# Graph hops on Trainium2: weighting before one-hots, and each piece of VectorE's work released by one gather's landing

**Trace summary.** The page is one execution under the profiler, slowest core; times in us unless marked ns, Lnnn a source line. Parts: engine busy times, 40 slices in busy tenths (PEclk is TensorE's granted clock), DMA queues, the critical chain, the costliest instruction groups (busy, mean ns, idle before and its releaser), DMA issues.

```text
span 6675.6 us, 87627 instructions
## 1 busy us (share of the span) xinstructions
PE 4131.0 (62%) x19868; PEld 3666.4 (55%) x19869; DVE 3540.6 (53%) x7015; ACT 423.1 (6%) x1409; POOL 4040.5 (61%) x4073
## 2 busy tenths in 40 slices
PE   2755655616778888865555545555544555555899
PEld 1444544515668888854454434554543455443899
DVE  6765656687855555435555525555534555544211
ACT  0111111110000000000000000000000000001000
POOL 0577767701057777767777767777776777774000
PEclk9655555558955555556656655556655655666999
DMA  2345566505632222222222222222222222232576
GB/s 55 108 140 146 147 158 144 149 14 149 179 83 77 76 76 76 72 61 77 76 76 76 78 57 75 76 77 77 76 64 70 76 76 76 78 72 77 206 268 233
DMA packets 538438, 671.65 MB, mean 101 GB/s; under 512 B 102388, under 2 KB 423419, under 8 KB 528412
## 3 DMA queue, kind: packets, MB, share of 16 engines
q0 software_dynamic: 143008, 320.73, 18.4%
q1 hardware_dynamic: 391970, 345.94, 17.3%
q10 hardware_dynamic: 3418, 4.48, 0.2%
HBM read 511.17 MB, written 160.80 MB: 101 GB/s over the span
## 4 chain that ended last, share of the span: by engine, by line
POOL 43%; issue 29%; PE 12%; DVE 7%; DMA 6%; SPq 1%; ACT 1%; DVEq 0%; POOLq 0%; ACTq 0%; PEldq 0%; PEld 0%
POOL U L675 43%; PE ps L1093 6%; PE ps L880 3%; DMA U<-edge_fe 2%; DMA U<-tab_f,stage 2%; DMA U<-tab_he,stage 1%; DVE U L1194 1%; DVE U L1495 1%; DVE U L1467 1%; DVE U L1113 1%; PE ps L956 1%; SPq L582 0%; DMA edge_fe<-U 0%; PE ps L869 0%; DMA tab_f<-U 0%
## 5 line engine op out<-in xcount | busy, mean ns | idle before, releaser
L675 POOL DMA_INDIRECT U<-tab_f,stage x3224 | 3159.8, 980 | 1356.2 <-issue 964.1
L880 PE MATMUL ps<-U 128*125 128x128 f32 x8160 | 2065.4, 409 | 1159.2 <-DVE U L1194 1157.4
L880 PEld LDWEIGHTS ps<-U 128*125 128x125 f32 x8160 | 1674.6, 292 | 1320.6 <-issue 1303.7
L1137 DVE TENSOR_TENSOR U<-dloc,iota_p 128x500 f32<-128x500 f32 x1225 | 840.4, 686 | 2040.9 <-DMA U<-tab_f,stage 1982.8
L675 POOL DMA_INDIRECT U<-tab_he,stage x806 | 838.5, 1040 | 430.5 <-issue 244.4
L869 PE MATMUL ps<-gap 128*128 128x125 f32 x2816 | 706.9, 430 | 393.1 <-DVE gap L1167 393.1
L869 PEld LDWEIGHTS ps<-gap 128*128 128x128 f32 x2816 | 631.1, 329 | 465.8 <-issue 465.8
L1194 DVE TENSOR_TENSOR U<-U,ex_it 128x512 f32<-128x512 f32 x1020 | 705.2, 691 | 0.0
L1167 DVE SCALAR_TENSOR_TENSOR gap<-gap,U,ps 128x125 f32<-128x125 f32 x1408 | 484.1, 344 | 154.0 <-DVE gap L1167 78.5
L877 PEld LDWEIGHTS ps<-w_it,U 128*125 128x125 f32 x1632 | 435.4, 327 | 200.9 <-issue 196.4
L981 PE MATMUL ps<-U 125*128 x1632 | 422.4, 441 | 181.6 <-ACT U L775 179.8
(11 more groups left out here) (237 smaller groups left out, 2091.3 us busy)
## 6 DMA issues: line engine op xcount, KB each, us to landing
adj<-gap SPq DMA_DIRECT2D x1408, 64.0 KB
edge_fe<-U SPq DMA_DIRECT2D x204, 256.0 KB, 2.7
U<-edge_fe SPq DMA_DIRECT2D x204, 256.0 KB, 3.0
U<-tab_f,stage POOLq DMA_INDIRECT x3224
ex_it<-adj SPq DMA_DIRECT2D x30, 1600.0 KB, 6.2
U<-adj SPq DMA_DIRECT2D x30, 1600.0 KB, 6.2
fe_a<-adj SPq DMA_DIRECT2D x15, 1600.0 KB, 6.2
U<-tab_he,stage POOLq DMA_INDIRECT x806
```

The costliest lines, as they stand in the source:

```text
L675: pool.indirect_dma_start(to[:, k, j, :], None, table, bass.IndirectOffsetOnAxis(ap=stage[:, k, j:j + 1], axis=0)).then_inc(got[k], 16)
L880: mm = nc.tensor.matmul(ps[0:BN, bass.ds(b * F, F)], hot[:, k, j, :], ga[:, k, j, :], start=False, stop=False, skip_group_check=True)
L1137: return v.tensor_tensor(to[:, (k + ahead) % SLOTS], dloc[:, bass.ds(item_of(r, k, ahead), G)].unsqueeze(2).to_broadcast([P, G, BN]), iota ...
```

**Starting point.**

- median of 3 runs: 6683.14 us (6679.89 to 6690.22)
- profiled execution: 6677.35 us
- its span: 6675.6 us
- POOL busy: 4040.5 us, 4073 instructions
- PE, PEld busy: 4131.0 and 3666.4 us
- DVE busy: 3540.6 us, 7015 instructions
- ACT busy: 423.1 us
- DMA: 671.65 MB, 101 GB/s in the mean

**Reference program.**

```python
for _ in range(HOP):                       # 5
    msg = f[src] * a[:, :, None]           # gather a row per edge, weight it per head
    agg = jax.ops.segment_sum(msg, dst, num_segments=n)
    f = (1.0 - ALPHA) * agg + ALPHA * feat0
```

**Patch.** In hops 1 to 4 the order of VectorE's work and its waits are written anew; the first hop keeps its order in a function of its own.

- The first gather of a group now counts on `got_first[k]`, the second on `got_second[k]`, the others stay on `got[k]`. `got_at` and the new `led_at` give the counts.
- For each group VectorE waits for all three, weights the rows, then waits until the next group's first gather has landed and makes the next group's one-hots. After them come, for even k, the sums of the step whose matmuls ran ahead of group k, and for odd k, once the next group's second gather has landed, the factors of the next step.
- Ahead of a hop's loop stand the first group's one-hots and the first step's factors.
- The counts that TensorE waits for are the same: two for each group.

```diff
@@ got_at
+            each = G if s == 0 else G - 2
+            before = 0 if s == 0 else G * ITERS + (G - 2) * ITERS * (s - 1)
             if k < SLOTS - 1:
-                return r * (16 * G) + 16 * G * (ITERS * s + 1)
+                return r * (16 * each) + 16 * (before + each)
...
+        def led_at(s, r):
+            return r * 16 + 16 * (ITERS * (s - 1) + 1)
@@ gather_pass
+                            landed = got if table is tab_he else (got_first, got_second, got, got)[j]
                             pool.indirect_dma_start(
                                 to[:, k, j, :], None, table,
-                                bass.IndirectOffsetOnAxis(ap=stage[:, k, j:j + 1], axis=0)).then_inc(got[k], 16)
+                                bass.IndirectOffsetOnAxis(ap=stage[:, k, j:j + 1], axis=0)).then_inc(landed[k], 16)
@@ message_pass
-                for r0, r1 in cut(0, 1, FULL_ITERS, BUILD_ITERS, ITERS) if s else cut(0, ITERS):
-                    if s and r0 == BUILD_ITERS:
-                        build_sums(s, BUILD_ITERS - 1, BSLOTS - 1)
-                    message_groups(s, r0, r1, s > 0 and r0 < BUILD_ITERS)
+                if s == 0:
+                    first_hop()
+                else:
+                    onehots(hot, 0, 0).then_inc(msgs_ready, 1)
+                    build_factors(s, 0, 0)
+                    for r0, r1 in cut(0, FULL_ITERS, BUILD_ITERS - 1, BUILD_ITERS, ITERS - 1, ITERS):
+                        message_groups(s, r0, r1)
@@ message_groups
-                        if building and k % 2 == 0:
-                            build_factors(s, r, k // 2)
-                            if k or r0:
-                                build_sums(s, r if k else r - 1, (k // 2 - 1) % BSLOTS)
-                        if s == 0:
-                            dve.wait_ge(loaded[k], r * 16 + 16)
-                        else:
-                            dve.wait_ge(got[k], got_at(s, r, k, r0))
-                        onehots(hot, r, k).then_inc(msgs_ready, 1)
...
-                        v.tensor_tensor(rows_, rows_, by, ALU.mult).then_inc(msgs_ready, 1)
+                        dve.wait_ge(got_first[k], led_at(s, r))
+                        dve.wait_ge(got_second[k], led_at(s, r))
+                        dve.wait_ge(got[k], got_at(s, r, k, r0))
+                        weigh(r, k)
+                        if k < SLOTS - 1 or r1 < ITERS:
+                            r_, k_ = (r, k + 1) if k < SLOTS - 1 else (r + 1, 0)
+                            dve.wait_ge(groups_done, r * SLOTS + (s * GROUPS + k + 2))
+                            dve.wait_ge(got_first[k_], led_at(s, r_))
+                            onehots(hot, r, k, 1).then_inc(msgs_ready, 1)
+                        if r0 < BUILD_ITERS and k % 2 == 0:
+                            build_sums(s, r, k // 2)
+                        elif r0 < BUILD_ITERS and (k < SLOTS - 1 or r1 < BUILD_ITERS):
+                            dve.wait_ge(got_second[k_], led_at(s, r_))
+                            build_factors(s, r_, k_ // 2)
```

More of the change, by code:

```diff
@@ L368, in gnn_stack @@
         got = [sem(f"got{k}") for k in range(SLOTS)]
+        got_first = [sem(f"got_first{k}") for k in range(SLOTS)]
+        got_second = [sem(f"got_second{k}") for k in range(SLOTS)]
         zeros_set = sem("zeros_set")
@@ L413, in got_at @@
         def got_at(s, r, k, r0):
+            each = G if s == 0 else G - 2
+            before = 0 if s == 0 else G * ITERS + (G - 2) * ITERS * (s - 1)
             if k < SLOTS - 1:
-                return r * (16 * G) + 16 * G * (ITERS * s + 1)
+                return r * (16 * each) + 16 * (before + each)
             skipped = PAD_ITEMS * s
             if r0 < FULL_ITERS:
-                return r * (16 * G) + 16 * (G * (ITERS * s + 1) - skipped)
-            return r * (16 * (G - 1)) + 16 * (G * ITERS * s - skipped + FULL_ITERS + G - 1)
+                return r * (16 * each) + 16 * (before + each - skipped)
+            return r * (16 * (each - 1)) + 16 * (before - skipped + FULL_ITERS + each - 1)
+        def led_at(s, r):
+            return r * 16 + 16 * (ITERS * (s - 1) + 1)
         def cut(*at):
@@ L1175, in build_sums, with weigh, first_hop @@
                 dve.wait_ge(acc_ready, r * BSLOTS + (steps_before(s) + u + 2))
-            def message_groups(s, r0, r1, building):
+            def weigh(r, k):
+                rows_ = ga[:, k].rearrange("p g (h d) -> p (g h) d", h=HEADS)
+                by = ex_it[:, bass.ds(item_of(r, k), G), :].rearrange("p g h -> p (g h)").unsqueeze(2).to_broadcast(
+                    [P, G * HEADS, HD])
+                v.tensor_tensor(rows_, rows_, by, ALU.mult).then_inc(msgs_ready, 1)
+            def first_hop():
+                with dve.Fori(0, ITERS) as r:
+                    for k in range(SLOTS):
+                        dve.wait_ge(loaded[k], r * 16 + 16)
+                        onehots(hot, r, k).then_inc(msgs_ready, 1)
+                        weigh(r, k)
@@ L1178, in message_groups @@
+            def message_groups(s, r0, r1):
                 with dve.Fori(r0, r1) as r:
                     for k in range(SLOTS):
-                        if building and k % 2 == 0:
-                            build_factors(s, r, k // 2)
-                            if k or r0:
-                                build_sums(s, r if k else r - 1, (k // 2 - 1) % BSLOTS)
-                        if s == 0:
-                            dve.wait_ge(loaded[k], r * 16 + 16)
-                        else:
-                            dve.wait_ge(got[k], got_at(s, r, k, r0))
```

**Predicted.** GpSimd's 3224 gathers on `tab_f` bound the kernel; 113 us of them are lengthenings beyond 0.945 us each, which the change can move. 113 - 17 - 4 + 2.4 = 94 us less gave 6587 us, range 6562 to 6630.

**Outcome.** New time over old: 0.9840, so faster.

The changed kernel takes 6573.3 us (median of 4 runs, 6571.1 to 6577.9) beside 6681.5 us for the kernel before (4 runs on the same chip): 0.9840 of it, 95% interval 0.9828 to 0.9852, 108 us less. The profiled execution has a span of 6570.2 us against 6675.6, 105.4 less.

The account below looks back on a forecast made before the run.

Parts of the forecast that it names:

- The law: Gathers on `tab_f`: excess is time from start to end of VectorE's instruction in flight, less 0.13 us; L1167 (PSUM input) excepted.
- Weighting and one-hots, 73 us: Third gathers of groups: the weighting in flight lengthens each by 0.09 us, 816 times; the change removes all 73 us.
- Factors, 40 us removed, 17 left: L1156: 0.115 us at each of 352 steps goes; at next groups' first gathers 0.05 each, 17 us, comes (0 to 52).
- Late landings, 4 us: Landings over 0.38 us late put released VectorE instructions on the next gather's start: 4 us lost, up to 20.
- Hops' ends, 2.4 us: After a hop's last landing only the weighting stands before TensorE: 0.60 us less at each of four ends.
- Added waits, TensorE and VectorE as bounds, sums at no cost: Hops: extra VectorE waits delay nobody, TensorE and VectorE stay under GpSimd's pace, sums (L1167) hold no gather: 0 us.
- 1 (cascade): Factors lengthen each first gather by 0.15 us, the weighting then catches second ones: 24 us slower, 6707 us; chance 0.04.
- 2 (lengthenings stay): Gathers are slowed by how much VectorE runs at all, so only 2.4 us is gained: 6681 us; chance 0.04.
- 4 (half the gain): Factors at 0.12 to 0.15 and late landings 20 us, or L1167 holding too: 43 us less, 6640; chance 0.12.
- 3 (a gather holds VectorE off): Released VectorE instructions start only at the running gather's end: some 290 us slower, 6975 us; chance under 0.01.
- the forecast's case: Whole kernel: gain of 70 to 105 us, so 6578 to 6613 us; chance 0.64.
- rival 5 (nothing left, 6568): No lengthening left in the gathers: 115 us less, 6568 us from the median, 6562 from the profiled execution; chance 0.15.

**Why the prediction was right, step by step.**

- *What bounds the kernel, and what can move.* The gathers' own time, and in it only the lengthenings. Right: 105.1 of the 105.4 us are L675's busy time.
- *The law* (time from a gather's start to the end of the instruction in flight, less 0.13 us; not where the second input is PSUM). Right for one-hots, weighting, L1164 and the leaky step once they had run for 0.10 us or more at the gather's start: 3665 such gathers with over 0.15 us still to wait, in seven traces, all were held, by what the law says to within 0.02 us. Its exception was shown by giving the sums a second SBUF input, and the experiments with a wait removed put the excess back at the place that the law names. But it lacks a condition: the instruction must have started some time before the gather. Of those that had run for less than 0.03 us at its start none of 49 held it, from 0.05 us on all did. L1156 and L1168 need longer, and that decided the next term but one.
- *Weighting and one-hots, 73 us.* 73.9 before, 1.1 after (all thirds).
- *Factors, 40 us removed, 17 left.* 37.9 before, 5.9 left. This is the term that was mis-sized, and that it came near is in part luck. Its place was wrong: the factors start 0.30 us after the fourth gather in the median (0.24 to 0.40 for most) and not 0.18. I had taken 1.73 us from any gather's end to the work that it releases; from second gathers it is 1.84 to 1.88. In 307 of 346 cases an L1168 with more than 0.15 us to go is then in flight at the next group's first gather, and the law as I had it makes 38 us of them, not 17. They cost 5.9 us, because of the condition that it lacks. Of 83 that had started 0.12 us or more before the gather 82 held it, for 5.2 us in all; of 119 that had started less than 0.08 us before it, none did. An example in the rows after is the gather at 3511.41: the second of the four of 3511.04 has 0.26 us to go, the law says 0.13 us more, and it takes 0.94. The timeline at that moment:

```profile
3511.30 0.37 DVE L1168 TENSOR_SCALAR gap<-iota_p,U,raw 128x125 f32<-128x125 f32 x1
3511.41 0.94 POOL L683 DMA_INDIRECT U<-tab_f,stage  x1 [0.30 <-ACT stage L746]
```

  This one had started 0.11 us before. Between 0.08 and 0.12 us 6 of 105 held the gather, while in the kernel before 325 of 343 did that had started 0.085 to 0.102 us before it. There they were the third of their four, at a fourth gather; here they are mostly the second, at a first one. What decides at this distance was not shown. Had I had the place right and the law as it stands, the forecast would have been 113 - 38 - 4 + 2.4 = 73 us and not 94.
- *Late landings, 4 us.* 1.1 us in thirds, 0.3 in fourths; some 2 us in all.
- *Hops' ends, 2.4 us.* The first gather of hop 2 stands 25.32 us after hop 1's last, before it was 25.80: 0.48 us. The next two ends gave 0.88 and 0.56 us. Three ends lie between gathers, and they gave 1.9 us, about 0.6 each.
- *Added waits, TensorE and VectorE as bounds, sums at no cost.* Right as to the time: the idle time before the gathers did not grow (1356.2 to 1354.8 us).
- *Sum.* 94 forecast, 105.4 in the profiled executions, 108 in the medians. The 11 us between the first two are the factors' 11.
- *Rivals.* 1 (cascade) did not come in the changed kernel, which has next to no excess in second gathers, but it is real: without the first wait its mechanism cost 23.5 us. 2 (lengthenings stay) and 4 (half the gain) fell, with 8.1 us left of 113.1, and 3 (a gather holds VectorE off) fell too: the weighting takes 0.69 us inside a gather. The time came to lie between the forecast's case and rival 5 (nothing left, 6568).

The Trainium skill's rule, page "SBUF — State Buffer", section "SBUF: two separate sides", names as what excludes a GpSimd instruction a VectorE instruction in a two-port mode or with two SBUF inputs. The traces agree in this direction: the gather waits for the end of an instruction with two SBUF inputs, and not for one whose second input is PSUM. It also waits for L1156 and L1168, which read one SBUF tile; no row here tells whether they are in a two-port mode. That whoever starts first keeps the ports for its whole instruction is not what these traces show for the gather: the weighting runs its 0.69 us inside one, an instruction that started less than 0.03 us before it does not hold it, and one kind is held by it for part of its run, as the last section tells.

**What to carry to other kernels.**

Where GpSimd's indirect DMAs set the pace, look at what VectorE has in flight when each of them starts, not at how busy VectorE is. In these traces an instruction with two SBUF inputs cost the rest of its run less 0.13 us, and so did a tensor_scalar from SBUF to SBUF (L1156); one with its second input in PSUM, a tensor_scalar from PSUM and a tensor_reduce cost nothing or next to it. Here the landing of an earlier gather kept step with the issue of the later ones, so a wait for it could place such work between two starts; but place it with room on both sides, since one lengthened gather shifts the next start and not the landing. And a gain made of such phases differed from chip to chip (82 to 108 us), so it is to be measured on several.

**What was not expected.**

A gather does hold VectorE back, at one point and for one kind of instruction. In the rows after, the four L1168 of 3501.13 take 1.27 us and those of 3511.04 take 1.13. One of them that starts 0.47 to 0.61 us after a gather's start can take up to 0.53 us instead of 0.34 (the line's durations, min/median/max in ns):

```profile
L1168 DVE TENSOR_SCALAR gap<-iota_p,U,raw x1408: 329/340/530, 1868.1 to 5855.0; 128x125 f32<-128x125 f32 x176
```

86 of 1404 in the hops took over 0.40 us, and in the kernel before 4. Others that start in the same stretch of a gather kept their time to within 0.01 us: 247 of the sums (L1179), 141 of L1417 in the score stage, 14 of L1164 and 8 of the one-hots. So of these L1168 alone, with one SBUF tile as input, is held inside a gather. It has no price here that shows: the idle time before the gathers did not grow.

The chips differ by more than an execution does: the kernel before took 6682, 6657, 6664 and 6679 us on four, and the changed kernel was faster by 82 us or more on each of the three where it ran. On chip B landings that were 0.02 us sooner go with 19 us less of lengthening at third gathers; the kernel before has no profile on chips A and C.
